# One-hot matrices of a routing pass: the scale moves from the slots' one-hots to the tiles', and GpSimd builds three of nine columns instead of two

**Profiler page.** The page is one execution under the profiler, slowest core; times in us unless marked ns, Lnnn a source line. Parts: engine busy times, 40 slices in busy tenths (PEclk is TensorE's granted clock), DMA queues, the critical chain, the costliest instruction groups (busy, mean ns, idle before and its releaser), DMA issues. The chain is left out here.

```text
span 1392.9 us, 26818 instructions
## 1 busy us (share of the span) xinstructions
PE 1332.3 (96%) x7203; PEld 792.8 (57%) x7203; DVE 1024.3 (74%) x2403; ACT 813.8 (58%) x2038; POOL 848.2 (61%) x923
## 2 busy tenths in 40 slices
PE   6888899999999999999999999999987899999996
PEld 2563556565555555555555555555584655555553
DVE  8999599999999989999989999998866322222100
ACT  7976577777777777767777777777553111111111
POOL 3775777777777777777777777777410344444411
PEclk9999799999999999999999999999999899999998
DMA  8315234434443444444433333333534255555511
GB/s 256 162 52 167 77 113 128 127 114 125 127 127 112 127 126 126 126 142 126 126 112 112 112 112 112 112 112 112 95 113 157 61 170 169 169 169 165 155 36 19
DMA packets 66656, 172.60 MB, mean 124 GB/s; under 512 B 15016, under 2 KB 23576, under 8 KB 65975
## 3 DMA queue, kind: packets, MB, share of 16 engines
q0 software_dynamic: 44208, 105.65, 27.6%
q1 hardware_dynamic: 22398, 66.38, 14.2%
HBM read 148.64 MB, written 18.08 MB: 120 GB/s over the span
## 5 line engine op out<-in xcount | busy, mean ns | idle before, releaser
L1169 PE MATMUL PS<-prod,oneh 128*64 128x256 f32 x2052 | 468.1, 382 | 5.6 <-DVE region_s L969 3.6
L549 POOL DMA_INDIRECT recs<-rec_d,inv_i x342 | 323.1, 945 | 115.3 <-issue 62.4
L560 POOL DMA_INDIRECT gath<-table_d,recs x342 | 323.6, 946 | 106.1 <-issue 80.3
L1169 PEld LDWEIGHTS PS<-prod,oneh 128*64 128x64 f32 x2052 | 269.4, 137 | 199.1 <-issue 76.4
L722 ACT ACTIVATE oneh<-oneh,recs 128x64 f32<-128x64 f32 x1026 | 282.0, 338 | 137.7 <-DVE oneh L946 135.1
L1162 PE MATMUL PS<-prod,oneh 128*64 128x256 f32 x1368 | 355.6, 392 | 0.0
L1150 PE MATMUL PS<-wf_sb,h_t 128*128 128x512 f32 x684 | 333.1, 610 | 2.9 <-DVE h_t L932 2.9
L957 DVE TENSOR_TENSOR prod<-PS,gath 128x768 f32<-128x768 f32 x342 | 323.4, 946 | 0.0
L729 ACT COPY PS<-c_rep 128x512 f32<-128x512 f32 x338 | 190.5, 583 | 87.3 <-DVE prod L957 86.3
L969 DVE TENSOR_TENSOR region_s<-region_s,PS 128x512 f32 x342 | 230.9, 675 | 13.2 <-issue 9.9
L955 DVE TENSOR_TENSOR prod<-PS,gath 128x256 f32<-128x256 f32 x342 | 142.7, 417 | 60.5 <-DMA gath<-table_d,recs 43.2
(11 more groups left out here) (259 smaller groups left out, 1475.4 us busy)
## 6 DMA issues: line engine op xcount, KB each, us to landing
region_r<-wu SPq DMA_DIRECT2D x16, 512.0 KB, 4.1
region_r<-wd SPq DMA_DIRECT2D x16, 512.0 KB, 6.8
region_u<-wu SPq DMA_DIRECT2D x16, 512.0 KB, 4.1
region_u<-wd SPq DMA_DIRECT2D x16, 512.0 KB, 6.6
recs<-rec_d,inv_i POOLq DMA_INDIRECT x342, 2.5
gath<-table_d,recs POOLq DMA_INDIRECT x342
region_u<-rec_in SPq DMA_DIRECT2D x1, 5168.0 KB, 21.4
rec_d<-region_u SPq DMA_DIRECT2D x1, 5168.0 KB
```

Source lines behind the costliest of these rows:

```text
L549: nc.gpsimd.indirect_dma_start(out=recs[:, q % RING, k, :], out_offset=None, in_=rec_d, in_offset=bass.IndirectOffsetOnAxis(ap=inv_i[:, t: ...
L560: nc.gpsimd.indirect_dma_start(out=gath[:, t % GRING, :], out_offset=None, in_=table_d, in_offset=bass.IndirectOffsetOnAxis(ap=recs[:, q % ...
L1169: return nc.tensor.matmul(to, oneh[:, slot, 1 + i, :], prod[:, slot, P_Q:P_B + i + 1:1 + i, :], start=i == 0, stop=i == 2, skip_group_chec ...
```

**Old kernel.**

| What | Value |
|---|---|
| Time, median of 3 runs | 1394.82 us (1394.47 to 1396.92) |
| Profiled execution: its time, its span | 1394.67 us, 1392.9 us |
| Routing pass, first to last one-hot of VectorE | 32.0 to 137.9 us |
| VectorE busy, 60 to 80 and 80 to 100 us | 20.00 and 20.00 of 20 us |
| Idle time of VectorE ahead of L873, all 323 | 0.8 us |
| TensorE's weight load at L1082 waiting for VectorE, 40 to 138 us | 19.9 us for L876, 9.6 us for L873 |
| TensorE at L1082 waiting for ScalarE, 40 to 138 us | 3.4 us |
| GpSimd at L535 waiting for TensorE to free the ring, 40 to 138 us | 23.4 us |

**Reference program.**

```python
x = x + gnn(layernorm(x), src, dst, edge_attr_20, edge_weight, edge_attr_3, ...)
#   in gnn: xs = x @ W_in2f_s; sj = xs[idx_j]            (one gathered row per edge)
#           W  = (softplus(f_ij @ Wf1 + bf1) @ Wf2 + bf2) * rcut
#           agg = segment_sum(concat(messages), idx_i)   (41250 edges onto 1250 nodes)
x = x + expert_choice_ffn(layernorm(x), Wg, W1, b1, W2, b2)
```

**Change tried.** A plane `names` of 128x323 is made once by GpSimd ahead of the pass: the column's power of two times the row's share. The tile one-hot takes its factor from this plane by a pointer to one element per partition, where before it was a number in the instruction. The slot one-hots lose their multiplication and its pointer on VectorE and GpSimd; on ScalarE bias and scale become numbers. GpSimd makes the slot one-hots of the columns with n % 9 in (0, 2, 4), 106 in all, where before it made 71; VectorE makes 78 of them, where before it made 113.

```diff
--- before.py
+++ after.py
@@ -53,7 +53,7 @@
 
 
 def by_pool(n):
-    return n >= 4 and n % 9 in (0, 4)
+    return n >= 4 and n % 9 in (0, 2, 4)
 
 
 OFFERED = [n for n in range(NCOLS) if by_pool(n)]
@@ -71,9 +71,9 @@
     return QUAD if left >= 1 else LAST
 
 
-def weight(n):
-
-    return math.ldexp(-1.0 if n >= HALF else 1.0, LEAST + n % HALF - 127)
+def field(n):
+
+    return LEAST + n % HALF - (SIGN if n >= HALF else 0)
 
 
 FIRST = 24
@@ -209,7 +209,8 @@
         h_flat = h_t[:, :, :].rearrange("p a b -> p (a b)")
         src_i = soft[:, 0, 0:NCOLS].bitcast(I32)
         share_i = sb("share_i", [P, 1], I32)
-        share = sb("share", [P, 2])
+        share = sb("share", [P, 1])
+        names = gath[:, 3, 0:NCOLS]
         parts = [h_flat[:, k * TILES:(k + 1) * TILES] for k in range(2)]
         tiles, upto, base = (h_flat[0:BUCKETS, k:k + 1] for k in range(3))
 
@@ -273,6 +274,7 @@
         pool_passed = sem("pool_passed")
         pe_passed = sem("pe_passed")
         s_null = sem("s_null")
+        s_names = sem("s_names")
         s_vec = sem("s_vec")
         s_recd = sem("s_recd")
         s_v = sem("s_v")
@@ -501,6 +503,12 @@
                                              base=0, pattern=[[1, P]], channel_multiplier=-1))
                 nc.gpsimd.tensor_copy(lower_h[:, :], lower[:, :]).then_inc(s_const, 1)
                 nc.gpsimd.memset(ones[:, :], 1.0).then_inc(s_const, 1)
+                for first, last in ((0, HALF), (HALF, NCOLS)):
+                    link(nc.gpsimd.tensor_scalar(names[:, first:last].bitcast(I32), iota_i[:, first:last],
+                                                 float(field(first) - first), 2.0 ** 23, ALU.add, ALU.mult))
+                link(nc.gpsimd.tensor_scalar(share[:, :], share_i[:, :], 1.0 / P, None, ALU.mult))
+                link(nc.gpsimd.tensor_scalar(names, names, share[:, 0:1], None, ALU.mult))
+                pool.sem_inc(s_names, 1)
                 nc.gpsimd.memset(null[:, :], 0.0).then_inc(s_null, 1)
                 nc.gpsimd.memset(c_rep[:, :], 0.0).then_inc(s_null, 1)
 
@@ -533,7 +541,7 @@
                         if n >= OH_RING:
                             pool.wait_ge(i_done, n - OH_RING + 1)
                         nc.gpsimd.tensor_scalar(slot_oh[:, n % OH_RING, :], iota_h[:, 0:P], bucket[:, n:n + 1],
-                                                share[:, 0:1], ALU.is_equal, ALU.mult).then_inc(i_hot, 1)
+                                                None, ALU.is_equal).then_inc(i_hot, 1)
 
                 offered_one_hots()
                 pool.wait_ge(s_table, 16 * BLOCKS)
@@ -606,7 +614,7 @@
                         act.wait_ge(i_done, TURNS[last - 1 - SCALAR_RING] + 1)
                     at, of = first % SCALAR_RING, first % (FAR * BATCH)
                     nc.scalar.activation(scalar_oh[:, at:at + last - first, :], far[:, of:of + last - first, :], ACT.Relu,
-                                         bias=share[:, 0:1], scale=share[:, 1:2]).then_inc(i_slot, 1)
+                                         bias=1.0, scale=-1.0).then_inc(i_slot, 1)
 
                 def slot_batches(first, last):
                     for b in range(first, last):
@@ -870,11 +878,11 @@
                     slot = n % OH_RING
                     if n >= OH_RING:
                         dve.wait_ge(i_done, n - OH_RING + 1)
-                    last = nc.vector.tensor_scalar(tile_oh[:, slot, :], iota_h[:, 0:TILES], target[:, n:n + 1], weight(n),
-                                                   ALU.is_equal, ALU.mult)
+                    last = nc.vector.tensor_scalar(tile_oh[:, slot, :], iota_h[:, 0:TILES], target[:, n:n + 1],
+                                                   names[:, n:n + 1], ALU.is_equal, ALU.mult)
                     if not by_scalar(n) and not by_pool(n):
-                        last = nc.vector.tensor_scalar(slot_oh[:, slot, :], iota_h[:, 0:P], bucket[:, n:n + 1],
-                                                       share[:, 0:1], ALU.is_equal, ALU.mult)
+                        last = nc.vector.tensor_scalar(slot_oh[:, slot, :], iota_h[:, 0:P], bucket[:, n:n + 1], None,
+                                                       ALU.is_equal)
                     last.then_inc(i_oh, 1)
 
                 def read_names(a, b):
@@ -897,8 +905,6 @@
                 link(nc.vector.memset(column_parts, 0.0))
                 dve.wait_ge(s_const, 5)
                 link(nc.vector.tensor_copy(iota_f[:, :], iota_i[:, 0:WIDE]))
-                for k in range(2):
-                    link(nc.vector.tensor_scalar(share[:, k:k + 1], share_i[:, :], (1.0, -1.0)[k] / P, None, ALU.mult))
                 link(nc.vector.tensor_copy(iota_h[:, 0:TILES], iota_i[:, :]))
                 dve.wait_ge(s_src, 16)
                 count_edges()
@@ -907,6 +913,7 @@
                 map_tiles()
                 pick_places()
                 split_places()
+                dve.wait_ge(s_names, 1)
 
                 for j in range(NCOLS):
                     column_one_hots(j)
```

**Forecast.** VectorE was taken to pace the kernel from 32 to 138 us; its one-hots would go from 95.9 to 101.7 us, about 6 us more passed on one for one, with GpSimd hidden: 1400.5 us, range 1395.5 to 1405.5 us.

**Effect.** Slower: a run takes 0.86% more time than it did.

The kernel after takes 1408.52 us (median of 10 runs, 1406.13 to 1410.31), the kernel before in the same comparison 1395.90 us (10 runs): ratio 1.0086, 95% interval 1.0075 to 1.0098, so 12.6 us slower. The profiled execution after took 1411.06 us with a span of 1409.3 us.

A forecast was written before the change was run, and what follows sets the result against it.

The forecast's parts named there:

- The price of a pointer: VectorE's one-hots in the routing pass: each pointer operand costs 52 to 55 ns, from one-element instructions of 206 and 154 ns.
- the sum: VectorE's one-hots over the routing pass: 436 x 0.22 = 95.9 us before, 88.8 + 12.9 = 101.7 us after.
- the quiet spacing: VectorE's start-to-start time per one-hot in the pass: 0.22 us before; 0.275 us for tiles, 0.165 us for slots after.
- The start of the tile loop: Behind the routing pass: whatever the pass gains or loses shifts the tile loop one for one, here about 6 us.
- GpSimd's third column: GpSimd in the routing pass: 106 one-hots for 71, at about 0.7 us each, 75 us in all, hidden.
- The rival, a second pointer that costs nothing and 1387 us: VectorE's tile one-hots: second pointer fetched beside the first, 7.7 us saved; chance 0.10 for faster by over 0.2%.

**Why the prediction was right in direction and too small.**

**Main cause.** The change gave each of the 323 tile one-hots of VectorE, the engine that paces the routing pass, a second pointer operand. That lifts the spacing from one start to the next from 0.22 to 0.28 us: 323 x 0.06 = 19.4 us. With this pointer added alone to the kernel before, it took 1416.88 us against 1395.26 us, 21.6 us more. What the change takes off VectorE is smaller: its slot one-hots went from 113 at 0.22 us to 78 at 0.16 us, from 24.9 to 12.5 us, a gain of 12.4 us. The difference is 7.0 us of the 12.6 us by which the kernel got slower. A further 4.1 us is VectorE running slower beside GpSimd's one-hots than before, and some 1.6 us lie between the pass and the tile loop.

These parts do not simply add. With the pointer taken out of the changed kernel again (a number in its place, and the row's share left out), it took 1400.95 us, about 7 us less, and was still 0.4% slower than before. The 19.4 us of the pointer were gone, but VectorE then lost 21.4 us beside GpSimd's one-hots and not 9.6 us.

**The price of a pointer: right, and shown.** The forecast took 52 to 55 ns per pointer. Its 52 ns are the difference of two instructions on one element, 206 and 154 ns, and it took as a sign of the same that a slot one-hot of 128 elements with two pointers lasted 302 ns and a tile one-hot of 344 elements with one 298 ns. The dearer of the two one-element instructions also has a second operation and other types, so the row alone could not give the price to the pointer; that it came out close was luck in part. What the runs add is that the operation is free: a pointer without an operation, on the tile one-hots, cost 0.06 us, and a pointer with its operation, off the slot one-hots, gave 0.06 us back. The forecast's spacings were 0.275 and 0.165 us, 5.8 us in sum, where 0.28 and 0.16 us and 7.0 us came.

**What failed: the sum took the quiet spacing for the whole pass.** The forecast added up VectorE's one-hots, 95.9 us before and 101.7 us after, at spacings read or derived where GpSimd had finished. Beside GpSimd's one-hots VectorE is slower, and this term was taken as nothing. It was 5.5 us before and is 9.6 us after. So the pass grew by 11.1 us (106.1 to 117.2 us) and not by 5.8. The trace before had the sign of it: its pass took 106.1 us where the sum gave 95.9 us, and VectorE's other work fills only 4.7 us of the difference. That the term comes with GpSimd is shown: in the changed kernel the spacing of tile one-hots averages 0.28 us where none of GpSimd's ran and 0.31 us where one did, and with all of GpSimd's one-hots given to VectorE the spacings are 0.28 and 0.16 us at 90 us as at 156 us. Why the term has the size that it has is open.

**The start of the tile loop moved nearly one for one.** It came 12.7 us later in the profiled executions where the pass grew by 11.1 us; the forecast had nothing for the rest. The 1.6 us fit eight products of TensorE right behind the pass, which took 5.38 us in place of 3.79 us at a lower granted clock (0.66 of 2.4 GHz in place of 0.93). Why the clock was lower was not tried. That 11.1 and 1.6 us make nearly the 12.6 us of the medians is in part chance, as the parts of the span behind the pass differ by a few microseconds from one profiled execution to another; 3.7 us more in the loop of that one execution are not explained. Of the 8.0 us between the forecast of 1400.5 us and 1408.52 us, 1.1 us come from the kernel before, 1394.82 us in the forecast and 1395.90 us in the comparison.

**GpSimd's third column: right that it is hidden, and it is the good part of the change.** One of its one-hots was forecast at 0.7 us without the second operation and took 0.74 us; GpSimd waited 25.7 us for ring places. Put alone into the kernel before, the third column brought 1390.46 us against 1397.03 us, 6.6 us faster; with the third column taken out, the changed kernel took 1411.70 us. But hidden was only GpSimd's own time, not what it costs VectorE. With both operations kept, which the forecast priced at 1.04 us each and 110 us in all, the one-hots of the third column alone had a median of 0.95 us and held VectorE up by 2.4 us at the end.

**The rival, a second pointer that costs nothing and 1387 us, is out.** The pointer added alone cost 21.6 us. Its sum would not have come either: with a number in place of the pointer the changed kernel took 1400.95 us, for the 21.4 us that VectorE lost beside GpSimd.

The Trainium skill, in the page SBUF — State Buffer, section Who interferes with whom, says that VectorE in a two-port mode and GpSimd take a shared pair of ports in turn, each for a whole instruction, and that the other one waits. This case's runs agree that VectorE is held up beside GpSimd: with the number in place of the pointer it got through 75 instructions in 20 us beside GpSimd's one-hots, where quiet spacings would give about 96. They do not show a block as long as GpSimd's recorded instruction: VectorE lost 0.06 to 0.20 us per one-hot of GpSimd, each of which took 0.73 to 1.07 us (median). No run shows in which mode VectorE's one-hots ran.

The Trainium skill, in the page VectorE: DVE Perf Modes, section The TRN2 errata — SBUF-src ops pay a fixed extra latency per instruction, says that VectorE's instructions with a source in SBUF are slower by a fixed cost each, and not by a constant factor. The traces agree in kind: 216 elements fewer bring a one-hot with two pointers and two operations from 0.28 to 0.22 us, so most of its time does not depend on its size.

**What to carry to other kernels.**

Ask on which instruction a per-partition factor is multiplied in, and how often that one runs: on VectorE the pointer cost 0.06 us each time, at 344 elements and at 128, so it belongs with the operand that is built least often, and a factor that is the same in every partition is a number in the instruction. Read the price of an instruction from start to start, both where the neighbouring engine is busy and where it is idle, and do not carry the quiet one over the whole stage. Before adding up a new sum, hold the sum for the kernel before against its measured stage: here 95.9 us stood against 106.1 us. Work handed to GpSimd has to be charged with what it costs VectorE; here a third column gained 6.6 us in the kernel before, and with a number for the pointer all three columns together lost some 6 us against none (1400.95 and 1396.52 us, each against its own run of the kernel before).

**What the runs showed of the hardware that was not expected.**

- A second pointer operand costs as much as 216 elements: one-hots of 344 elements with one pointer and of 128 elements with two are both spaced by 0.22 us. Over all four kinds the spacings were 0.16 (128 elements, one pointer), 0.22, 0.22 and 0.28 us (344 elements, two pointers). The first kind has one operation and the others two, and the second operation does not show in the spacing.
- What VectorE loses per GpSimd one-hot, over its quiet spacings, depends on the pair of instructions: 5.5 / 71 = 0.08 us and 6.4 / 106 = 0.06 us with one pointer on the tiles and two operations on GpSimd, 10.5 / 71 = 0.15 us with two pointers and two operations, 9.6 / 106 = 0.09 us and 5.5 / 71 = 0.08 us with two pointers and one operation, and 21.4 / 106 = 0.20 us with one pointer and one operation. Why the last pair is so dear was not tried and stays open.
- VectorE's recorded durations drifted from 0.29 to 0.36 us for the same slot one-hot at an unchanged spacing of 0.16 us, in the kernel without one-hots on GpSimd.
- On ScalarE four slot one-hots (128x512) took a mean of 800 ns with bias and scale read by pointer in the kernel before and 615 ns with both as numbers in the kernel after; TensorE waited little for ScalarE (1.8 us from 40 to 150 us after).
